# Gated cross-attention and feed-forward on one core: reordering the opening, the value projections and the transposing transfers

### What does this kernel compute?

```python
# x (4, 1024, 256), ctx (4, 154, 256), 16 heads of 16, hidden 768
def xattn(q_input, kv_input, key_padding_mask):
    q = q_input @ W_Q + b_Q; k = kv_input @ W_K + b_K; v = kv_input @ W_V + b_V
    # each reshaped to (B, 16, S, 16)
    sim = einsum('bhqd,bhkd->bhqk', q, k) / sqrt(16)
    sim = where(mask, neg_inf, sim)
    out = einsum('bhqk,bhkd->bhqd', softmax(sim), v)
    return out.reshape(B, 1024, 256) @ W_O + b_O
def ffn(x):                      # integer weights / 127
    return (silu(x @ wg.T) * (x @ wu.T)) @ wd.T
x = x + tanh(g_xattn) * xattn(layernorm(x), ctx, mask)
x = x + tanh(g_ffn) * ffn(layernorm(x))
```

### What was edited?

- The queries' bounce to DRAM is cut in two: the high parts of chunks 0 and 1 are issued by ScalarE, the low parts by SyncE. The first half's key bounce is issued by GpSimd. The second half's keys are bounced and stacked around the first half's queries in a new order, and the load of chunk 4 is issued earlier.
- On TensorE the keys of half 1 are projected ahead of the queries of chunk 0.
- The values of batch 0 go to the score banks, and those of batches 1, 2 and 3 are made in halves 0, 1 and 2 of the loop, in slots where later halves do the output projection, and in accumulator 1. ScalarE copies them out there.
- VectorE's statistics of chunks 2 and 3 and the low parts of chunk 1's queries stand at other places between the maxima.
- GpSimd adds the output bias to the rows one chunk ahead inside the loop, instead of to three chunks before it.
- In the loop, the transposing transfer of chunk c + 3 is issued ahead of the weight loads, the stacking of the maxima of half (c + 1, 0) and the query bounce of half (c + 2, 1).

```diff
@@ -350,15 +350,18 @@
...
+            def bounce_low(n, t):
+                if n < 2:
+                    sp.wait_ge(q_lo_first, DT * n + t + 1)
+                else:
+                    sp.wait_ge(q_lo_done, DT * (n - 2) + t + 1)
+                sp.dma_start(q_scratch[n % 2, t, :, 1], q_lo[:, t, :]).then_inc(q_bounced[t], 16)
             def bounce_q(n, t):
-                for part, (source, done) in ((0, (q_hi, q_hi_done)), (2, (q_hi, q_hi_done)), (1, (q_lo, q_lo_done))):
-                    if done is q_lo_done and n < 2:
-                        sp.wait_ge(q_lo_first, DT * n + t + 1)
-                    elif done is q_lo_done:
-                        sp.wait_ge(q_lo_done, DT * (n - 2) + t + 1)
-                    else:
-                        sp.wait_ge(q_hi_done, DT * n + t + 1)
-                    sp.dma_start(q_scratch[n % 2, t, :, part], source[:, t, :]).then_inc(q_bounced[t], 16)
+                sp.wait_ge(q_hi_done, DT * n + t + 1)
+                for part in (0, 2):
+                    sp.dma_start(q_scratch[n % 2, t, :, part], q_hi[:, t, :]).then_inc(q_bounced[t], 16)
+                bounce_low(n, t)
@@ -407,24 +410,24 @@
...
             load_x(2)
-            bounce_k(0)
-            bounce_q(0, 0)
+            bounce_low(0, 0)
             stack_k(0)
+            bounce_low(0, 1)
             stack_q(0, 0)
             bounce_k(1)
-            bounce_q(0, 1)
+            stack_q(0, 1)
             stack_k(1)
-            stack_q(0, 1)
             load_x(3)
+            bounce_low(1, 0)
+            load_x(4)
+            bounce_max(0, 0)
+            stack_q(1, 0)
+            stack_max(0, 0)
             transpose_x(2)
-            bounce_max(0, 0)
-            bounce_q(1, 0)
-            stack_max(0, 0)
-            stack_q(1, 0)
-            bounce_q(1, 1)
+            bounce_low(1, 1)
             bounce_max(0, 1)
             stack_q(1, 1)
-            load_x(4)
             stack_max(0, 1)
@@ -444,6 +447,8 @@
...
                     bounce_max(c + 1, 0)
+                if c + 3 < PREPARED:
+                    transpose_x(c + 3)
                 if c in (3, 4):
@@ -452,8 +457,6 @@
...
                     bounce_q(c + 2, 1)
-                if c + 3 < PREPARED:
-                    transpose_x(c + 3)
@@ -557,10 +560,13 @@
...
+            pool.wait_ge(k_high, 1)
+            for part in (0, 1):
+                pool.dma_start(k_scratch[0, :, part], k_hi[:, 0].rearrange("p b k -> p (b k)")).then_inc(k_bounced[0], 16)
+            pool.wait_ge(k_split, 1)
+            pool.dma_start(k_scratch[0, :, 2], k_lo[:, 0].rearrange("p b k -> p (b k)")).then_inc(k_bounced[0], 16)
             prepare(1)
             prepare(2)
-            for n in range(3):
-                add_bias(n)
             for c in range(CHUNKS):
@@ -583,8 +589,10 @@
...
                 multiply(half - 1)
-                if c + 3 < CHUNKS:
-                    add_bias(c + 3)
+                if c == 0:
+                    add_bias(0)
+                if c + 1 < CHUNKS:
+                    add_bias(c + 1)
                 if c + 2 < CHUNKS:
@@ -619,6 +627,11 @@
...
+            def bounce_high(n, t):
+                act.wait_ge(q_hi_done, DT * n + t + 1)
+                for part in (0, 2):
+                    act.dma_start(q_scratch[n % 2, t, :, part], q_hi[:, t, :]).then_inc(q_bounced[t], 16)
             def exp_step(half, k):
@@ -642,8 +655,9 @@
...
             def v_copies(b):
-                full, rest = v_banks(b)
-                act.wait_ge(v_psum, 2 * b + 1)
+                full, rest = (st_bank[0], st_bank[1]) if b == 0 else (acc[1], acc[1][:, DIM:2 * DIM])
+                act.wait_ge(v_psum, 2 * b + (1 if b == 0 else 2))
                 act.copy(v_full[:, b, :, 0:DH], full[:, 0:DIM].rearrange("q (h d) -> q h d", d=DH)).then_inc(v_step, 1)
@@ -657,15 +671,13 @@
...
-            def v_banks(b):
-                return (mx[b][:, 0, :], mx[b][:, 1, :]) if b < 2 else (st_bank[0], st_bank[1])
             xt_copy(0, 0)
             k_high_part(0)
-            v_copies(0)
             q_copy(0, 0)
+            bounce_high(0, 0)
             q_copy(0, 1)
             k_high_part(1)
+            bounce_high(0, 1)
             act.wait_ge(gate_params, 48)
@@ -675,13 +687,13 @@
...
             act.activation(wo[:], wo[:], ACT.Copy, scale=att_gate[:, 0:1]).then_inc(wo_ready, 1)
-            v_copies(1)
-            v_copies(2)
+            v_copies(0)
             xt_copy(1, 0)
             xt_copy(1, 1)
-            v_copies(3)
             q_copy(1, 0)
+            bounce_high(1, 0)
             q_copy(1, 1)
+            bounce_high(1, 1)
@@ -699,6 +711,8 @@
...
                             o_copy(half - OUT_LAG)
+                        elif k == 7:
+                            v_copies(half + 1)
@@ -787,14 +801,13 @@
...
             q_low(0, 0)
+            k_sums(1)
             q_low(0, 1)
-            k_sums(1)
             k_low(1)
...
                                      ALU.add).then_inc(bo_ready, 1)
-            chunk_stats(2)
@@ -842,15 +855,20 @@
...
-            for t in range(DT):
-                for v in range(UNITS):
-                    max_unit(0, t, v)
-                    if t == 1 and v in (1, 4):
-                        q_low(1, v // 4)
-                    if t == 1 and v == 0:
-                        max_rows(0, 0)
+            max_units(0, 0, 0)
+            chunk_stats(2)
+            for v in range(2, UNITS, 2):
+                max_units(0, 0, v)
+            q_low(1, 0)
+            max_unit(0, 1, 0)
+            max_rows(0, 0)
+            max_unit(0, 1, 1)
+            max_units(0, 1, 2)
+            q_low(1, 1)
+            max_units(0, 1, 4)
+            chunk_stats(3)
+            max_units(0, 1, 6)
             max_rows(0, 1)
-            chunk_stats(3)
@@ -1007,6 +1025,12 @@
...
                 if i < 0:
+                    if half and tile == 0 and k == 0:
+                        pe.wait_ge(pv_turned, GROUPS * half)
+                    elif tile == 0 and k == 0:
+                        pe.wait_ge(q_lo_first, DT + 2)
+                    v_part(half + 1, k, tile == 1)
                     return
@@ -1038,24 +1062,23 @@
...
                     pe.wait_ge(o_copied, half - OUT_LAG + 1)
-                elif half:
-                    pe.wait_ge(pv_turned, GROUPS * half)
                 else:
-                    pe.wait_ge(q_lo_first, DT + 2)
+                    pe.wait_ge(v_step, 2 * (half + 2))
                 values(half, 1)
-            def v_project(b):
-                full, rest = (mx[b][:, 0, :], mx[b][:, 1, :]) if b < 2 else (st_bank[0], st_bank[1])
+            def v_part(b, k, is_rest):
+                full, rest = (st_bank[0], st_bank[1]) if b == 0 else (acc[1], acc[1][:, DIM:2 * DIM])
                 at = KEYS * b
-                for k in range(DT):
-                    last = pe.matmul(full[:, 0:DIM], ctx[:, k, at:at + FULL], wv[:, k, :],
-                                     start=(k == 0), stop=(k == DT - 1))
-                last.then_inc(v_psum, 1)
-                for k in range(DT):
+                if is_rest:
                     for q in range(HALF_PAIRS):
...
                                          start=(k == 0), stop=(k == DT - 1))
-                last.then_inc(v_psum, 1)
+                else:
+                    last = pe.matmul(full[:, 0:DIM], ctx[:, k, at:at + FULL], wv[:, k, :],
+                                     start=(k == 0), stop=(k == DT - 1))
+                if k == DT - 1:
+                    last.then_inc(v_psum, 1)
@@ -1071,17 +1094,17 @@
...
                 x_transposes(0, t)
-            pe.wait_ge(v_params, 16)
-            v_project(0)
+            k_project(1)
             pe.wait_ge(wq_split, 1)
...
                 q_project(0, t)
-            k_project(1)
-            v_project(1)
             pe.wait_ge(k_sum, 4)
-            v_project(2)
+            pe.wait_ge(v_params, 16)
+            for is_rest in (False, True):
+                for k in range(DT):
+                    v_part(0, k, is_rest)
             pe.wait_ge(bv_ready, 1)
@@ -1091,24 +1114,20 @@
...
             pe.wait_ge(k_fixed, 32)
-            pe.wait_ge(v_step, 4)
             for t in range(DT):
...
                     max_unit(0, t, v)
-                    if t == 0 and v in (1, 2):
-                        pe.wait_ge((bo_ready, q_lo_first)[v - 1], v)
-                        x_transposes(1, v - 1)
-                    if t == 0 and v == 4:
-                        pe.wait_ge(v_step, 6)
-                        v_project(3)
-                    if t == 0 and v == 6:
+                    if t == 0 and v in (3, 4):
+                        pe.wait_ge((bo_ready, q_lo_first)[v - 3], v - 2)
+                        x_transposes(1, v - 3)
+                    if t == 0 and v in (5, 6):
                         pe.wait_ge(xt_done, DT * 2)
-                        q_project(1, 0)
-                    if t == 1 and v == 1:
```

(6 more changed lines are left out.)

### Where does the old version spend its time?

The page is one execution under the profiler, slowest core; times in us unless marked ns, Lnnn a source line. Parts: engine busy times, 40 slices in busy tenths (PEclk is TensorE's granted clock), DMA queues, the critical chain, the costliest instruction groups (busy, mean ns, idle before and its releaser), DMA issues. The chain is left out here.

```text
span 395.5 us, 6516 instructions
## 1 busy us (share of the span) xinstructions
PE 332.6 (84%) x2406; PEld 158.1 (40%) x2406; DVE 266.4 (67%) x511; ACT 182.0 (46%) x352; POOL 177.4 (45%) x153
## 2 busy tenths in 40 slices
PE   0977418869799897996998899889999999999983
PEld 0544102312333332432333233344655655656652
DVE  3966727958778586585476665349888797884661
ACT  1343015645666565464464565135444344353430
POOL 6289551745887575764646434204413323120000
PEclk9998756968999898696697888899999999999998
DMA  7568571372543455245344300001140440531111
GB/s 214 148 188 197 140 190 45 81 163 83 113 122 96 103 153 119 59 133 106 87 122 89 56 2 0 2 0 30 27 108 11 96 107 0 108 80 28 54 55 56
DMA packets 60642, 35.32 MB, mean 89 GB/s; under 512 B 35832, under 2 KB 59816, under 8 KB 60608
## 3 DMA queue, kind: packets, MB, share of 16 engines
q1 hardware_dynamic: 59840, 34.46, 35.0%
q0 software_dynamic: 208, 0.15, 0.5%
q10 hardware_dynamic: 560, 0.26, 0.2%
HBM read 15.85 MB, written 11.60 MB: 69 GB/s over the span
## 5 line engine op out<-in xcount | busy, mean ns | idle before, releaser
L805 DVE TENSOR_REDUCE neg_max<-mx 128x4 f32<-128x616 f32 x128 | 97.3, 791 | 54.6 <-PE mx L922 54.3
L624 ACT ACTIVATE probs<-st_bank 128x512 f32<-128x512 f32 x160 | 89.7, 595 | 68.6 <-PE st_bank L966 65.8
L922 PE MATMUL mx<-k_stack,q_stack 49*128 49x154 f16 x512 | 46.3, 252 | 22.1 <-DVE neg_max L805 14.0
L1485 DVE SCALAR_TENSOR_TENSOR n_hidden<-n_up_bank,n_silu 128x512 f32<-128x512 f32 x48 | 32.6, 681 | 28.8 <-PE n_up_bank L1512 25.2
L1436 ACT ACTIVATE n_silu<-n_gate_bank 128x512 f32<-128x512 f32 x48 | 28.0, 595 | 51.7 <-PE n_gate_bank L1512 51.7
L1512 PE MATMUL n_gate_bank<-xt,w_gu 128*128 128x512 f16 x192 | 49.3, 379 | 1.8 <-PEq L335 1.8
L1512 PE MATMUL n_up_bank<-xt,w_gu 128*128 128x512 f16 x192 | 49.3, 379 | 0.0
L922 PEld LDWEIGHTS mx<-k_stack,q_stack 49*128 49x128 f16 x512 | 20.9, 99 | 68.5 <-issue 34.2
L997 PE MATMUL acc<-wo,att_t 128*128 128x256 f32 x112 | 43.7, 509 | 0.0
L546 POOL TENSOR_TENSOR att<-tp,inv 128x512 f32<-128x512 f32 x16 | 16.9, 1056 | 55.4 <-DVE inv L823 55.4
L966 PE MATMUL st_bank<-q_stack,k_stack 50*128 50x512 f16 x128 | 38.3, 427 | 3.1 <-ACT probs L624 2.7
(11 more groups left out here) (131 smaller groups left out, 444.1 us busy)
## 6 DMA issues: line engine op xcount, KB each, us to landing
q_stack<-q_scratch SPq DMA_DIRECT2D x32, 192.0 KB, 3.4
x_sb<-in_x_dram SPq DMA_DIRECT2D x8, 512.0 KB, 5.1
q_scratch<-q_hi SPq DMA_DIRECT2D x32, 128.0 KB
out_dram<-x_sb SPq DMA_DIRECT2D x7, 512.0 KB, 3.3
q_scratch<-q_lo SPq DMA_DIRECT2D x16, 128.0 KB
k_stack<-k_scratch SPq DMA_DIRECT2D x4, 240.0 KB, 4.6
wi_gu<-in_w_gate_t_dram SPq DMA_DIRECT2D x1, 768.0 KB, 4.6
wi_gu<-in_w_up_t_dram SPq DMA_DIRECT2D x1, 768.0 KB, 4.6
```

The source lines that it names most:

```text
L624: act.activation(probs[:, k, :], st_bank[k % 2][:, :], ACT.Exp, scale=EXP_SCALE).then_inc(exp_done, 1)
L805: dve.tensor_reduce(neg_max[:, t, :, UNIT_PAIRS * w:UNIT_PAIRS * (w + 1), tile], mx[v % 2][:, :, 0:UNIT_PAIRS * KEYS].rearrange("q r (a k) ...
L922: return pe.matmul(mx[v % 2][:, r, KEYS * a:KEYS * a + KEYS], q_stack[rows, n % 2, p, P * tile:P * tile + P], k_stack[rows, p, n // PER_BA ...
L1485: dve.scalar_tensor_tensor(hidden[:, h % 2, :], up_bank[use % FFN_BANKS][:, :], HIDDEN_SCALE * WEIGHT_SCALE / X_SCALE, silu[:, use % FFN_B ...
```

### How long did it take before?

| | |
|---|---|
| time, median of 3 runs | 398.02 us (396.86 to 399.12) |
| profiled execution, its own time | 397.47 us |
| its span | 395.5 us |
| TensorE busy | 332.6 us (84%) |
| VectorE busy | 266.4 us (67%) |
| ScalarE busy | 182.0 us (46%) |
| GpSimd busy | 177.4 us (45%) |
| mean granted TensorE clock | 0.898 |
| TensorE busy, 50 to 60 us | 1.73 of 10 us |
| TensorE busy, 80 to 110 us | 23.47 of 30 us |

### What did the forecast say?

TensorE was taken to pace the loop, with its stalls on others as what can be won. 398 less 4.8 (opening, net) less 10 (transposed-x waits) gave about 383 us, 8 in 10 between 375 and 392.

### What happened to the run time?

New time over old: 0.9401, so faster.

The kernel after takes 374.76 us (median of 4 executions, 373.04 to 381.19) beside 398.06 us (396.86 to 399.12) for the kernel before: a ratio of 0.9401, 95% interval 0.934 to 0.9462, or 23.3 us less.

The account below looks back on a forecast made before the run.

Parts of the forecast that it names:

- the loop's term: In the loop, issuing the transposing transfer earlier wins back 10 of the 12.7 us TensorE waits for transposed x.
- 4.8 for the opening: Net gain credited to the opening, in us: 4 + 2.9 + 6.7 - 8.8 = 4.8.
- 4 us from issuing on three engines: Opening: ScalarE and GpSimd share SyncE's issuing, stacks start 1 to 3 us sooner; 4 of 8.1 us waits won.
- 2.9 from the values of batch 3 leaving the opening: Opening: the fourth batch's value matmuls, 2.9 us between first units, leave it; the other two moved batches sat in waits.
- 6.7 from the early load: Opening: chunk 4's load, issued right after chunk 3's, lands long before it is needed; TensorE's stall of 6.7 us comes back.
- 8.8 for the values made in the loop: Loop: three halves each take about 2.9 us of value matmuls in otherwise unfilled slots, a cost of 8.8 us.
- The other side: Loop: late GpSimd split stalls six chunks' first scores about 3 us each, value work unhidden, about 403 us; slower: chance 0.05.

### Why was the prediction right in direction and too small in size?

**The cause.** The gain comes from one line's place: in the loop the transposing transfer of x is issued ahead of the second half's query bounce, whose low part comes late from GpSimd. (A bounce writes the queries to DRAM, from where they are stacked.) With only that move made in the kernel before, it took 375.69 us where it had taken 397.95; with everything but that move, no execution of the kernel was under 401.71 us. The kernel after takes 374.76 us. That SyncE holds later issues behind a semaphore wait is visible in the trace of the kernel before: for the first of the five waits the split x was ready at 71.8 us, the transfer left at 79.45, right behind the low query bounce at 78.77, which followed the end of GpSimd's work on that part at 78.74, and TensorE stood 3.47 us for it until 84.05; before the other four waits the transfer left 7.4 to 9.1 us after its input was ready. The Trainium skill, "DMA: Bandwidth & Descriptors", section "Anatomy of one DMA — SWDGE (gpsimd) path", describes transfers that GpSimd issues, where this one is SyncE's; it says that the wait on a semaphore happens in the issuing sequencer before dispatch, and the DMA engines themselves do not wait. By that rule a transfer is late through what stands ahead of it in its sequencer, and the trace agrees, with the 7.6 us between the split and the issue.

**The step that failed: the loop's term.** The prediction was 383 us, from 398 less 4.8 for the opening and 10 for the loop; 374.76 us were measured. For the loop it counted 10 of the 12.7 us that TensorE waits for the transposed x. The loop gave 21.8 us between VectorE's first and last reciprocal, which end the first and the last of the 16 halves. The idle time was sized about rightly; what it did to the clock was put at nothing. In the kernel before, the granted clock was 1.00 in the 3 us before the first wait, fell to 0.77 in its 3 us, and was 0.50 for the next 9 us; over 83 to 198 us it was 0.84, and after the change 1.00. Four useless float32 matmuls put inside each of the five waits, transfer as late as before, brought the clock to 1.00 and the time from 397.95 to 385.23 us, although filler and remaining waits together still took 12.6 us. The time from the first to the last reciprocal fell by 13.0 us with it, and by 20.2 us with the transfer's move alone. So some 13 us of the loop's gain are the clock's, and by difference 7 to 9 are the waits themselves, a little under the 10 counted. The size was readable beforehand: the prediction had the wait rows and the whole-run clock of 0.898, but did not lay the clock's windows beside the waits. A granted clock of 0.84 over the 115 us from 83 to 198 us gives, as an estimate, 0.16 x 115 = 18 us for the most that a full clock could return there. The Trainium skill, "TensorE: Matmul & The Clock Gate", section "HAM oscillation — how this bites in real kernels", describes a matmul loop that waits for a DMA in each round and then starts the next round at the slow clock; the trace here agrees, at 0.50 from 84 to 93 us.

**The opening: net 4.8 us forecast, none measured.** The forecast was 4 us from issuing on three engines, 2.9 from the values of batch 3 leaving the opening and 6.7 from the early load, less 8.8 for the values made in the loop. The first reciprocal came at 74.74 us, after 73.83 before. The terms fared differently:
- The load of chunk 4 was sized rightly. Issued early alone, it took the kernel from 397.95 to 390.49 us, 7.5 us (6.2 by the profiled executions) where 6.7 had been counted.
- The values moved into halves 0 to 2 were sized about rightly as busy time of TensorE: 4.4 us in half 0 at half clock and 0.70 + 0.70 + 1.07 = 2.5 us in each of halves 1 and 2 at full clock, 9.4 against 8.8 counted. That they would cost 5.9 us net (8.8 less 2.9) is not borne out: with the values of batches 1 to 3 back in the opening the kernel took 373.85 us, 0.9 us less and inside the spread.
- The 4 us from three issuing engines did not arrive. The wait for stacked queries did fall from 8.1 to 3.9 us, but other waits replaced it: 4.55 us of VectorE for maxima that ScalarE scaled only behind its work on the next queries, and 3.21 us of TensorE for VectorE. Of the 4.55 us some 2.3 are ScalarE's wait for TensorE's projection and 1.2 its own issuing of the bounce. The first scores started at 54.32 us, 2.4 later than before.
- The clock was left out here as well. TensorE, with the values gone from the opening, was busy for 0.14 us from 26 to 30 us, and its clock was 0.57 from 30 to 54 us and 0.56 from 54 to 71 us, where it had been 0.74 and 0.66. Two matmuls of chunk 1's query projection took 1.04 us where they had taken 0.60. That the emptied opening is the reason is not shown: with the values back in it the clock was 0.68 and 0.74, and the same two matmuls still took 1.04 us.

The transfer's move and the early load alone gave 368.07 us, so all the rest of the change together, forecast to cost about 2 us (8.8 less 2.9 and 4), costs 6 to 7. Issuing on three engines was not tried by itself; how the cost is shared out between the issues, the values and the clock is not settled.

**The other side.** The fear that the maxima's stacking, now behind the transfer's issue of about 3 us, would stall each chunk's first scores did not come true: in the loop of the kernel after TensorE waits once for the stacked maxima, 1.5 us. The 403 us named for that case do not follow from its own terms either: six stalls of 3 us alone are 18 us.

### What carries over to other kernels?

A short wait of TensorE in a steady loop can cost more than its own length, through the slow clock behind it: lay the granted clock in windows of a few microseconds beside the waits before sizing what their removal brings. In a queue that issues many transfers in order, look for one whose input is ready long before its issue, and put it ahead of the transfers whose inputs come late. A bundle of reorderings should be taken apart: here two of its moves gave 29 us and the others took 6 to 7 back.

### What was not expected of the hardware?

- Adding work made the kernel faster: 20 extra float32 matmuls on TensorE, 10 us of them, took 12.7 us off.
- Not every wait of 2 us cost the clock. Behind a wait of 2.01 us that ended at 108.25 us the clock stayed at 1.00; behind one of 2.04 us that ended at 154.75 us it was 0.50 from 155 to 161 us. Behind the one of 3.23 us that ended at 182.95 us it was 0.50 from 183 to 195 us. The windows behind the first two:

```profile
107.00:110.00 3.00, 1.75 (x12) 0.60 (x12) 1.58 (x3) 0.67 (x2) 0.56 (x1) 1.00 0.72 170
110.00:113.00 3.00, 3.00 (x22) 1.50 (x21) 2.19 (x5) 2.86 (x6) 2.50 (x2) 1.00 0.53 164
```

```profile
155.00:158.00 3.00, 3.00 (x12) 0.69 (x10) 1.06 (x2) 0.95 (x2) 0.23 (x1) 0.50 0.40 84
158.00:161.00 3.00, 3.00 (x13) 1.13 (x12) 1.51 (x2) 1.42 (x3) 2.68 (x2) 0.50 0.13 26
```

- The slow stretch lasts although TensorE is busy in it: from 183 to 195 us before, TensorE shows 12.00 of 12 us busy at a clock of 0.50.
